# Reciprocals spread by GpSimd and turned by one transposition, inverse degrees turned from one column, and a new order of work, in a four-layer graph network

**Profiler page.** How to read it: one execution, slowest core, us unless ns; L and a number is a source line. 1 busy time by engine, 2 the same in 40 slices (tenths; PEclk the granted TensorE clock), 3 DMA queues, 4 the chain that set the end, 5 groups by cost and what they waited for, 6 DMA issues and landing times. The chain is left out here.

```text
span 1817.7 us, 37518 instructions
## 1 busy us (share of the span) xinstructions
PE 1662.0 (91%) x13393; PEld 947.1 (52%) x13393; DVE 1538.8 (85%) x3299; ACT 1168.2 (64%) x2193; POOL 435.9 (24%) x416
## 2 busy tenths in 40 slices
PE   4887699999999899999999999999999999999776
PEld 2553266455664466555664556545664556644123
DVE  4755589979999699988999799997999799986983
ACT  3985498467974489546984589656983688735102
POOL 4410001104520144102520044102531044202400
PEclk8999799999999999999999999999999999999998
DMA  7401320135200541015300351006310341003200
GB/s 196 152 1 38 79 71 2 36 61 162 71 25 1 105 140 48 24 25 136 121 25 12 78 155 60 25 8 144 118 35 14 76 125 57 1 2 58 81 1 12
DMA packets 123138, 117.40 MB, mean 65 GB/s; under 512 B 72384, under 2 KB 98240, under 8 KB 122944
## 3 DMA queue, kind: packets, MB, share of 16 engines
q1 hardware_dynamic: 122944, 114.85, 23.8%
HBM read 77.08 MB, written 4.19 MB: 45 GB/s over the span
## 5 line engine op out<-in xcount | busy, mean ns | idle before, releaser
L1467 DVE TENSOR_TENSOR uT<-uT,G 128x512 f32<-128x512 f32 x752 | 502.3, 677 | 19.1 <-PE G L1111 18.6
L1110 PE MATMUL G<-onehot,high 128*128 128x512 f16 x776 | 295.1, 380 | 41.4 <-DVE uT L1467 32.6
L773 ACT ACTIVATE masked<-masked,negmax 128x1024 f32<-128x1024 f32 x256 | 299.3, 1169 | 52.0 <-DVE negmax L1302 51.4
L982 PE MATMUL AB<-ident,masked 128*128 128x128 f32 x2048 | 316.1, 279 | 15.4 <-ACT probT L784 10.7
L784 ACT ACTIVATE probT<-AB 128x512 f32<-128x512 f32 x512 | 304.9, 606 | 33.6 <-PE AB L982 27.0
L982 PEld LDWEIGHTS AB<-ident,masked 128*128 128x128 f32 x2048 | 247.3, 143 | 115.6 <-issue 31.7
L1111 PE MATMUL G<-onehot,low 128*128 128x512 f16 x776 | 294.5, 380 | 0.0
L711 POOL TENSOR_SCALAR edge<-raw 128x1024 uint8<-128x1024 int32 x64 | 235.8, 3684 | 185.9 <-DMA raw<-in_adj_dram 151.1
L1302 DVE CUSTOM_DVE_ANT_0 masked<-AB,edge 128x1024 f32<-128x1024 f32 x192 | 233.1, 1214 | 17.1 <-PE AB L982 14.9
L972 PE MATMUL AB<-stack 128*128 128x512 f16 x512 | 157.4, 390 | 22.7 <-DVE negmax L1302 10.9
L1110 PEld LDWEIGHTS G<-onehot,high 128*128 128x128 f16 (+1 forms) x776 | 75.3, 97 | 160.7 <-issue 101.8
(11 more groups left out here) (180 smaller groups left out, 2670.9 us busy)
## 6 DMA issues: line engine op xcount, KB each, us to landing
raw<-in_adj_dram SPq DMA_DIRECT2D x128, 512.0 KB, 3.7
stack<-probT SPq DMA_DIRECT2D x128, 128.0 KB, 2.5
ah<-in_x_dram SPq DMA_DIRECT2D x8, 512.0 KB, 4.1
ax<-in_x_dram SPq DMA_DIRECT2D x8, 512.0 KB, 4.4
out_dram<-hc SPq DMA_DIRECT2D x8, 512.0 KB, 4.7
edgeT<-edge SPq DMA_TRANSPOSE x64, 3.3
rows<-in_rows_dram SPq DMA_DIRECT2D x1, 320.0 KB, 4.9
probT<-in_wihT_dram SPq DMA_DIRECT2D x1, 192.0 KB, 3.3
```

Of the source, the lines that this page charges most:

```text
L773: nc.scalar.activation(masked[:, s % WINDOWS, :], masked[:, s % WINDOWS, :], ACT.Exp, scale=-1.0, bias=negmax[:, s:s + 1], accum_out=rowsu ...
L982: last = nc.tensor.transpose(PT[:, j, t * P:(t + 1) * P], masked[:, s % WINDOWS, m * P:(m + 1) * P], ident[:, :])
L1110: nc.tensor.matmul(bank, high[:, t, :], hot[:, half(j)], start=True, stop=False)
L1467: nc.vector.tensor_tensor(uT[:, half(j)], uT[:, half(j)], wait_filled(dve, turn), op=ALU.max).then_inc(empty(turn), 1)
```

**Starting point.**

| what | value |
|---|---|
| time, median of 3 | 1810.8 us (1810.09 to 1815.83) |
| profiled execution's own time | 1819.46 us |
| its span | 1817.7 us |
| TensorE matmul | 1662.0 us, 91% |
| TensorE weight load (overlaps the matmuls) | 947.1 us, 52% |
| VectorE | 1538.8 us, 85% |
| ScalarE | 1168.2 us, 64% |
| GpSimd | 435.9 us, 24% |
| DMA | 117.40 MB, 65 GB/s |

**Reference program.**

```python
def _layernorm(x, axis=-1, eps=1e-05): ...
h = jnp.maximum(_layernorm(x), 0.0)
# layer 0: attention over the edges, 4 heads of 32
attn = jnp.einsum('bhnd,bhmd->bhnm', q, k) * scale
attn = jnp.where(adj[:, None, :, :] == 0, NEG, attn)
attn = jax.nn.softmax(attn, axis=-1)
out = jnp.einsum('bhnm,bhmd->bhnd', attn, v)
out = out.transpose(0, 2, 1, 3).reshape(Bx, Nx, C) @ Wo.T + bo
out = (out - mu) * jax.lax.rsqrt(var + EPS) * gamma + beta
# layer 1: three steps of message passing into a GRU
for i in range(3):
    m = jnp.einsum('bnd,de->bne', h, weight[i])
    aggr = jnp.einsum('bst,bsd->btd', A, m)
    h = _gru_cell(aggr, h, w_ih, w_hh, b_ih, b_hh)
# layer 2: maximum over the first 25 neighbours of each node, then a linear layer
vals, idx = jax.lax.top_k(scores, 25)
agg = feats.max(axis=2)
out = jax.nn.relu(jnp.concatenate([X, agg], -1) @ W + b)
# layer 3: two relational convolutions over the edges of value 1, averaged by degree
deg = jnp.maximum(masks.sum(axis=2), 1.0)[..., None]
agg = jnp.einsum('bij,bid->bjd', masks[r], x) / deg[r]
h = jax.nn.elu(x @ w_root + b + agg @ w_rel[r])
```

**Modification.**

- Reciprocals of the row sums: before, TensorE took each of the four columns of `rinv` as a broadcast operand of a matmul against the identity, four matmuls into four partition groups of the bank. Now GpSimd copies the four columns, each 32 times, into a new tile `spread` of 128 by 128 elements (job `spread`), and TensorE turns this tile with one transposition. The reciprocals wait for `spread` instead of the turning.
- Inverse degrees: before, VectorE widened 8 columns to 8 by 128 elements, and TensorE turned the wide tiles. Now TensorE reads each column as a broadcast operand of the transposition.
- Loads: the first graph's `x_load` and its first `raw1` load now come after its last stacking transfer.
- The constants of the plan and the offsets of the due times have other values, so the order of issue is another.

```diff
-PERIOD, BEGIN, STEP, RECUR, LAYER = 267.28, 253.75, -1.37, 71.46, 42.82
-CHOOSE, SLOT, CONVOLVE, SLACK = 193.02, 3.07, -633.5, 0.01
-EDGE, EDGE1, RANK, TURN_EDGE = 281.74, -1048.47, -36.37, 573.58
-LATE, RAW, TABLE = 3, 4, -259.94
+PERIOD, BEGIN, STEP, RECUR, LAYER = 228.05, 214.78, -2.19, 94.83, 7.67
+CHOOSE, SLOT, CONVOLVE, SLACK = 169.02, 3.15, -200.44, 0.01
+EDGE, EDGE1, RANK, TURN_EDGE = 253.06, -693.36, -41.21, 771.48
+LATE, RAW, TABLE = 3, 4, -328.09
...
-        add("sp", 2.4, ("x_load", g), *both("x_add", g - 1), lag=2.2, due=due)
+        add("sp", 2.4, ("x_load", g), *both("x_add", g - 1), *([] if g else [("stack", g, HEADS - 1)]), lag=2.2, due=due)
...
-            add("dve", 0.09, ("recip", g, t), ("exp", g, HEADS * t + HEADS - 1), ("turn_recip", g, t - 2), due=due)
-            add("pe", 0.45, ("turn_recip", g, t), ("recip", g, t), ("weigh", g, t, 1), due=due)
+            add("dve", 0.09, ("recip", g, t), ("exp", g, HEADS * t + HEADS - 1), ("spread", g, t - 2), due=due)
+            add("pool", 0.6, ("spread", g, t), ("recip", g, t), ("turn_recip", g, t - 2), due=due)
+            add("pe", 0.12, ("turn_recip", g, t), ("spread", g, t), ("weigh", g, t, 1), due=due)
...
-            add("sp", 2.4, ("raw1", g, t), ("edge1", g, t - 1) if t else ("edge1", g - 1, TILES - 1), lag=2.0,
+            add("sp", 2.4, ("raw1", g, t), ("edge1", g, t - 1) if t else ("edge1", g - 1, TILES - 1), *([] if g else [("stack", g, HEADS - 1)]), lag=2.0,
...
-        add("dve", 1.04, ("deg", g), ("degree", g), due=due)
+        add("dve", 0.25, ("deg", g), ("degree", g), due=due)
...
+                def spread_recip(g, t):
+                    n = count(g, TILES, t)
+                    pool.wait_ge(recip_ready, n + 1)
+                    if n >= 2:
+                        pool.wait_ge(recip_turned, n - 1)
+                    nc.gpsimd.tensor_copy(spread[:, t % 2, :].rearrange("p (a b) -> p a b", a=HEADS),
+                                          rinv[:, t % 2, :].unsqueeze(2).to_broadcast([P, HEADS, HEAD])).then_inc(recip_spread, 1)
...
                 def turn_recip(g, t):
                     n = count(g, TILES, t)
-                    pe.wait_ge(recip_ready, n + 1)
-                    for hd in range(HEADS):
-                        last = nc.tensor.matmul(O[HEAD * hd:HEAD * (hd + 1), P:2 * P],
-                                                rinv[:, t % 2, hd:hd + 1].to_broadcast([P, HEAD]), ident[:, :],
-                                                start=True, stop=True)
-                    last.then_inc(recip_turned, 1)
+                    pe.wait_ge(recip_spread, n + 1)
+                    nc.tensor.transpose(O[:, P:2 * P], spread[:, t % 2, :], ident[:, :]).then_inc(recip_turned, 1)
...
                 def turn_deg(g, j):
-                    pe.wait_ge(degwide_ready, g + 1)
-                    turn_half(f"{g}.degrec{j}", j, lambda t: degwide[:, t, :])
+                    pe.wait_ge(deg_ready, g + 1)
+                    turn_half(f"{g}.degrec{j}", j, lambda t: deg[:, t:t + 1].to_broadcast([P, P]))
...
                     if count(g, TILES, t) >= 2:
-                        dve.wait_ge(recip_turned, count(g, TILES, t) - 1)
+                        dve.wait_ge(recip_spread, count(g, TILES, t) - 1)
...
                     wait_drained(dve, turn)
-                    link(nc.vector.reciprocal(deg[:, :], deg[:, :]))
-                    nc.vector.tensor_copy(degwide[:, :, :],
-                                          deg[:, :].unsqueeze(2).to_broadcast([P, TILES, P])).then_inc(degwide_ready, 1)
+                    nc.vector.reciprocal(deg[:, :], deg[:, :]).then_inc(deg_ready, 1)
```

More of the change, by code:

```diff
@@ L41 @@
 MOST_KEY = (SLOTS - FIXED) * 2 * TILES + 2 * TILES - 1
-PERIOD, BEGIN, STEP, RECUR, LAYER = 267.28, 253.75, -1.37, 71.46, 42.82
-CHOOSE, SLOT, CONVOLVE, SLACK = 193.02, 3.07, -633.5, 0.01
-EDGE, EDGE1, RANK, TURN_EDGE = 281.74, -1048.47, -36.37, 573.58
-LATE, RAW, TABLE = 3, 4, -259.94
[L46 to L51, removed]
+PERIOD, BEGIN, STEP, RECUR, LAYER = 228.05, 214.78, -2.19, 94.83, 7.67
+CHOOSE, SLOT, CONVOLVE, SLACK = 169.02, 3.15, -200.44, 0.01
+EDGE, EDGE1, RANK, TURN_EDGE = 253.06, -693.36, -41.21, 771.48
+LATE, RAW, TABLE = 3, 4, -328.09
+OFFSETS = {"barred": -56.8, "bhigh": -4.4, "blend": 5.5, "deg": 15.3, "exp": 62.1, "gate_hn": 36.6, "gate_in":
+           -530.3, "gather": 90.2, "masked": -10.2, "max": -62.9, "maxdeg": -43.8, "onehot": 78, "pick":
+           -40.6, "prob_T": -243.2, "project": -94.9, "recip": 49.8, "scores": -400.3, "shift_a": 41,
+           "state_low": 21.3, "tanh_r": 3.8, "tanh_z": 111.2, "turn_b": 75.1, "turn_prob": 18.2, "turn_recip":
+           -11.6, "turn_state": 5.8, "v_keep": 5.1, "weigh": 71.3, "x_load": -149.7, "x_mean": 25.7, "x_mid":
+           16.6, "x_scale": -29.2, "y_add": -6, "y_mean": 60}
 RINGS = {"a": 4, "b": 3}
@@ L472, in program @@
         rinv = sb("rinv", [P, 2, HEADS], f32)
+        spread = sb("spread", [P, 2, P], f32)
         attU = sb("attU", [P, NODES], f32)
@@ L494, in program @@
         deg = sb("deg", [P, TILES], f32)
-        degwide = elu_e[:, :, :].rearrange("p a b -> p (a b)").rearrange("p (t c) -> p t c", t=TILES)
         degrec = sb("degrec", [P, NODES], f32)
@@ L539, in program @@
         picked = [[sem(f"picked{g}_{j}") for j in range(HALVES)] for g in range(BATCH)]
-        pool_done, degwide_ready = sem("pool_done"), sem("degwide_ready")
+        recip_spread = sem("recip_spread")
+        pool_done, deg_ready = sem("pool_done"), sem("deg_ready")
         d_ready, dhigh_ready, dlow_ready = sem("d_ready"), sem("dhigh_ready"), sem("dlow_ready")
@@ L712, in edge1_tile @@
                                             op1=ALU.mult).then_inc(edge1_ready, 1)
-                does = {"idents": idents, "rstd_b": rstd_of("b"), "rstd_c": rstd_of("c"),
+                does = {"spread": spread_recip, "idents": idents, "rstd_b": rstd_of("b"), "rstd_c": rstd_of("c"),
                         "rstd_d": rstd_of("d"), "rstd_y": rstd_tile("y"),
```

**Predicted.** TensorE was taken to bound the kernel, busy 220.94 of 227 us in a middle stretch. Savings of 17 us (TensorE), 2 us (VectorE) and 2 us (start) summed to about 21 us, giving 1790 us, range 1766 to 1813 us.

**After the run.** Run time stayed within half a per cent, down by 0.32%.

The kernel takes 1808.93 us after the change (median of 20 runs, 1801.49 to 1814.17), against 1815.03 us before (median of 20 runs, 1809.25 to 1819.52). The ratio is 0.9968, with a 95% interval of 0.9958 to 0.9978: 0.3% faster, about 6 us. The forecast was 1790 us, with a range down to 1766 and up to 1813 us: right in direction, with the time inside the range, but the gain was under a third of the 21 us that were summed up.

A forecast was written before the change was run, and what follows sets the result against it.

The forecast's parts named there:

- The start: First graph's start: holding its convolution loads back behind the stacking transfers, for which scores wait 3.78 and 4.18 us, gives 2 us.
- TensorE's 17 us: Turning of reciprocals on TensorE: one transposition of 0.154 us replaces 0.425 us per tile; 0.27 us over 64 tiles gives 17 us.
- VectorE's 2 us: Inverse degrees on VectorE: eight widening copies of 0.69 us go, 5.6 us; counted as 2 us, VectorE being nearly as full.
- The new order: Order of nearly all work, from new plan constants: not priced; 6 us idle per graph leaves little gain, possibly more loss.
- The rival: Transposition waits behind GpSimd's 3.68 us conversions in a third of 64 tiles, 2 us each: 42 us, 1832 us; slower 0.16.

**Why the prediction was right in direction and wrong in size.**

**The main cause.** The measured 0.3% comes from the place of the first graph's loads. With only the x load and the convolution loads held behind the last stacking transfer, the kernel took 1809.3 us against 1815.1 us (ratio 0.9973); the whole change took 1808.9 us against 1815.0 us (0.9968). With everything changed but this, it took 1816.9 us against 1817.1 us (0.9993). Everything else together is worth nothing that can be measured: the two new ways of turning, below called the new parts (one transposition of a tile that GpSimd spreads, and inverse degrees turned from one column), and the new constants, which give a new order of work.

**The start, forecast at 2 us: right mechanism, too small.** The forecast saw that a convolution load was issued between the stacking transfers (28.62 us) and that scores waited 3.78 and 4.18 us for stacking. It counted 2 us for holding the loads back. In the trace with the loads alone moved, the transfers landed in 2.5 us (median) and not 3.5 us, and the third head's scores started 3.5 us sooner. It missed a second effect on the same queue: a convolution load that waits for GpSimd's conversion holds back the attention's own edge loads behind it. One of these was issued at 34.51 us instead of 38.56 us. It also missed that TensorE's granted clock rose sooner: it stood at half of full speed from about 26 us on, for 10.2 us and not 13.7 us, worth at most 1.7 us by my estimate (half of 3.4 us). In three pairs of kernels that differ in the loads alone, the first graph's last scores came 5.9, 3.3 and 6.5 us sooner. The whole kernel gained 5.8 us by the medians, 4.9 us by the ratio (2 to 7 us by its interval). So the term was about 5 us, not 2, and the later graphs kept it. The Trainium skill, DMA: Bandwidth & Descriptors, section Issuing engines are not separate DMA queues, states that transfers run on the same 16 DMA engines and interleave, whichever engine started them. The trace agrees that they share: a stacking transfer took up to 5.6 us from issue to landing beside the loads and at most 2.6 us without them.

**TensorE's 17 us: right as work, wrong as time.** The forecast read that TensorE was busy 220.94 of 227 us and concluded that what leaves it leaves the time "almost in full". This is the step that failed. The work did leave: the distance taken by the turnings (from the end of the matmul before to the start of the one behind) fell by 18.9 us with only the spreading and its single transposition added to the kernel before, in its own order of issue, and by 22.6 us in the kernel after. But that kernel with the spreading alone took 1814.0 us against 1815.1 us (ratio 0.9999, interval 0.9986 to 1.0012). In the four middle graphs of that trace, at full clock, TensorE's matmuls were busy 5.2 us less than before and idle 5.3 us more, and the stretch took 828.2 us against 828.1 us. Two waits grew by 5.6 us together: the one for ScalarE's copy of transposed probabilities (0.2 to 3.2 us) and the one for VectorE's neighbour maximum (6.8 to 9.4 us). TensorE reached these hand-overs sooner and stood there longer. A busy share of 97% did not mean that every microsecond of it set the end.

The step did not fail in every order of work. With the new order and the loads' new place in both, the kernel took 1831.75 us with the old parts and 1808.93 us with the new ones, 23 us less, more than the forecast's 17 and 2 us. But the forecast read the step from the kernel before, and in that order it gave nothing. It put the new order at no term, and that order costs about as much with the old parts as the new parts then give back.

The size per tile was also taken from the wrong row. A transposition in a long row of its kind costs 0.154 us of busy time; a single one took 17.7 / 64 = 0.277 us. A negative or short distance around it shows that most of this record overlaps its neighbours. By busy time the saving was 9.5 us, by distance 22.6 us; that the forecast's 17 us lies between them is luck.

**VectorE's 2 us, for the wide copy that went: not seen.** Both parts together in the old order gave a ratio of 0.9989 with an interval of 0.9975 to 1.0003. Against the spreading alone (0.9999) this leaves room for 2 us, but the intervals overlap.

**The new order: little to gain and more to lose held, but for another reason.** The forecast argued from the idle time left in a middle stretch, 6 us per graph, and gave the order a wider range and no term. With the new parts and the loads, the new constants changed nothing (0.9968 with them, 0.9963 without). With the old parts they cost 17 us in spite of the better place of the loads (1831.75 against 1815.11 us), and 22 us beside the kernel with the loads alone moved (1809.27 us). The four middle graphs, from the first scores of the fourth to those of the eighth, took 828.1 us in the old order with the old parts, 827.1 us with the new ones, 839.5 us in the new order with the old parts, and 823.9 us in the kernel after. So the new order only works with the new parts: in it the change from old to new parts is worth 15.6 us over these four graphs, more than the distance that the turning itself takes there (by the traces 18.5 us over all 64 tiles with the old parts, -1.5 us with the new, so 10 us for half of the graphs). What the new order wins in the middle it lost ahead of it. With the loads put back and the new parts, the first graph's first scores started at 32.2 us in the new order and at 28.2 us in the old one, and the fourth graph's at 634.8 us against 625.8 us. Why the new order bears the old parts so badly was not isolated, nor which of the two does it. The plan now counts 0.12 us for turning the reciprocals where it counted 0.45 us, which fits, but that is an argument and no run shows it.

**The rival, 1832 us because the transposition waits for GpSimd behind its conversions:** it did not happen. The copies took 0.52 us on average, and with the spreading in the old order TensorE's weight loads waited for one once, for 0.2 us. In the kernel after, GpSimd itself waited 154.2 us for the reciprocals.

**What stays open:** which chain of work sets the pace of the middle graphs in the old order. The trace shows two waits of the matmuls that grew, and no run took either of them away. At the start, no run separates the x load from the convolution loads, or the sooner landing from the sooner edge loads and the sooner clock.

**What to carry to other kernels.**

A busy share close to the span says that an engine is full, not that its time is passed on: before counting a saving, look at whether the engine waits at hand-overs near the place, for there the saving can turn into a longer wait. In a queue that issues transfers in order, ask of each early load whether it is needed before those behind it, and whether it waits for an engine; holding back two kinds of load at the start was worth more here than 19 us freed around TensorE's turnings. When a change and a re-tuned order come together, measure the four combinations: here the new order with the old parts cost 0.9%, the new parts in the old order gave nothing measurable, and the gain was in neither.

**What the runs showed that I had not expected.**

- The same parts are worth 1.0 us or 15.6 us over four graphs, depending on the order of issue.
- With the order unchanged on every engine, 18.9 us freed around the turnings of the fullest engine changed the time by nothing within 0.14%.
- A shift won in the first 120 us (3.3 to 6.5 us in three pairs of traces) lasted through all eight graphs, where a saving in every graph did not.
- Runs of one kernel spread by about 10 us, and the spread follows the granted clock: over 29 runs of the kernel before, 0.001 less of the mean granted clock went with 1.2 us more (correlation -0.82). The kernels with the spreading alone, both new parts, the new order alone and the loads alone differ from the kernel before by at most 0.0005 in their mean clocks. In the comparison of the other two the kernel before had 0.0017 less, 2 us by that slope. By this estimate both new parts with the loads would still be about 5 us faster, and the kernel after with the loads put back about 1 us slower than before.
